# A perceiver block on eight cores: the prologue of its cross attention reordered

## The chip, the cores and the metric

One Trainium2 chip, all 8 cores. Each core computes half of one batch element's 128 latent rows (64 rows), reads its own inputs and exchanges nothing with the others. The metric is the device time of the slowest core, in microseconds (us). Cores 0 to 3 lie on one die, 4 to 7 on the other.

## The reference

`x` is (4, 128, 128), the context `ctx_1024` (4, 2048, 128), with a mask of the context's rows. Six blocks follow each other, each added to `x`; the last four are short tails here. What matters is the first, a cross attention with 16 heads of 64 over 2048 context rows and the 128 latents themselves:

```python
xn = layer_norm(x, g1, b1)                # x: the context
ln_lat = layer_norm(latents, g2, b2)      # latents: _layernorm(x)
q = ln_lat @ Wq
kv = jnp.concatenate([xn, ln_lat], axis=1) @ Wkv
k, v = jnp.split(kv, 2, axis=-1)          # then to 16 heads of 64
weight = jnp.einsum('bhld,bhnd->bhln', q * scale, k * scale)
weight = jnp.where(full_mask[:, None, None, :], weight, neg)
weight = jax.nn.softmax(weight, axis=-1)
out = jnp.einsum('bhln,bhnd->bhld', weight, v)
return out @ Wout
```

It is followed by a causal attention with squared softplus, a mixture of experts, an attention over the raw context, an encoder block, and a second mixture of experts.

## The kernel before

The kernel is written by hand, engine by engine: each of the five queues (TensorE `pe`, ScalarE `act`, VectorE `dve`, GpSimd `pool`, and `sp` for transfers) runs its instructions strictly in the order written, and semaphores join them. There is no planner; lists of steps such as `LATENT_STEPS` and `pass_steps(k)` are walked by each engine in its own loop, and each engine does its share of a step (`mx_step`) in that order.

**How attention is tiled.** Keys and values are never formed. Instead of k = LN(x) Wk the queries are multiplied by the key weights (`Q`, 128 channels wide, a product of `wkT` and `qT`), and the scores are products of Q with the normalised, transposed context. The affine of the layer norms (g, b) goes into small matrices `tt` that are multiplied onto the weights (fills `wk`, `wq`, `wv`, line 468). Column 0 of each normalised row in `xf` is replaced by ones (`key_ones`). Values go the same way over `wvT` and `wvo`. float32 accuracy comes from splitting every operand into a high part (`xTh`, `Qh`, `probh`, copied by ScalarE) and a low part (`xTl`, `Ql`, `probl`, a subtraction on VectorE or GpSimd). There are 4 passes of 4 heads (`NQ`, `QH`), each over 17 tiles of 128 keys (`KT`; tile 16, `CT`, is the latents).

**The prologue**, where the change lies, does this before the first scores: latents normalised twice (lines 1194 to 1206); two halves of the context, 8 tiles each, get statistics (`key_stats`, line 1176), a power on GpSimd for rstd (`key_power`, line 1524), then 8 normalising instructions each on VectorE (`key_normalise`, line 1188); the tiles are transposed on TensorE into three held banks (`held_keys`, line 603) and one more (`key`), and ScalarE copies them out (line 1027). Beside that, TensorE multiplies Wq by `tt` (two `wq` fills), then by the latents (`q`, into `qT`), forms four `wk` fills, and `Q` for the first pass.

**The maxima.** The softmax's maximum is taken ahead of the scores, in single products: 16 `max` steps (one product 128x512, one reduction on VectorE, line 1234) and the latents' `lat` (line 1238), then the negated maxima `nm` (line 1241), which are turned on TensorE (`mT`) and added to a row of Q (`low_row`, from the row `qrow` that ScalarE copied out of Q's bank, line 960). Only then can the first scores run. Between the maxima TensorE does other fills (`BESIDE_MAXIMA`): four `wv` and six `wvo` copies in three fills, each of which waits until ScalarE has copied both setup banks out.

**Banks.** `mx` steps take three PSUM banks in turn: step n of `MX_ORDER` uses bank n mod 3, and TensorE waits in `mx_start` (line 513) until step n - 3 has been read. A `Q` step takes two banks at once. Of `Q` and `key` ScalarE copies the high part and VectorE then subtracts it, which is what frees the bank. The order of the numbers before is: mask 0 to 3, key 4 (latents), q 0, q 1, Q 0 0, Q 0 1, key 3, max 0 to 15, lat, mT, Q 1 0, Q 1 1.

**After the maxima** (the gap): ScalarE writes the high part of the lowered rows (`row_high`, line 414), copies the rows and Qh of the second pass, one more `wvo` fill, and then starts the exponentials (`expo`, line 982) and high parts (`high`, line 988), two to three tiles ahead of TensorE.

**Transfers.** SP issues x, mask, the first half of Wkv (512 KB), the context in two halves of 512 KB, the second half of Wkv, Wout, and then the weights of later blocks; ScalarE issues the constants, the columns and Wq (512 KB).

## Time and profile before

| | |
|---|---|
| median of 3 runs | 261.76 us (261.44 to 262.27) |
| profiled execution | 262.05 us |
| its span, slowest core | 260.3 us (core 6) |
| spans of the cores | 256.0 to 260.3 us |
| busy: TensorE, weight loads | 230.3 us (88%), 166.8 us (64%) |
| busy: VectorE, ScalarE, GpSimd | 177.7 us (68%), 143.1 us (55%), 74.2 us (29%) |
| chain that ended last, by engine | PE 59%, DVE 25%, ACT 7%, DMA 4% |

The span counts from the first to the last instruction of a core; the rest of the execution's time lies around it. PE is TensorE, PEld its weight loads, DVE VectorE, ACT ScalarE, POOL GpSimd, SP the queue of transfers. Busy shares are means over stages with different limits: the page's slices show TensorE at nine tenths or more from some 50 to 165 us, which is attention, and lower and uneven before and after. A matmul's duration in a row has its pipeline's drain in it, so in a run of them starts are closer together than durations. In a timeline row, what stands in brackets is the time for which the engine sat idle before it, and what ended it.

### The profile page before, as it was taken

To read this page: it belongs to the slowest core of one execution; us is meant where nothing else is said; L and a number is where in the kernel's file an instruction comes from. 1 tells how busy PE (TensorE), PEld (TensorE's weight loads), DVE (VectorE), ACT (ScalarE), POOL (GpSimd) and SP (SyncE) were. 2 spreads that over 40 slices of the span, in tenths; PEclk is the share of its full clock that TensorE was granted. 3 is DMA by queue.
4 is the path that set the end of the run, shared out by engine and by line. 5 is a ranking of instruction groups with operands and counts; after the bars stand their busy time and mean duration, and the time that the engine had idled before them with its cause. 6 is when DMAs were issued, how large, how long until landed. Compare 5 with 4: busy or idle time off the path is not lost.

```text
span 260.3 us, 3987 instructions; the slowest of 8 cores (256.0 to 260.3 us)
## 1 busy us (share of the span) xinstructions
PE 230.3 (88%) x1368; PEld 166.8 (64%) x1377; DVE 177.7 (68%) x488; ACT 143.1 (55%) x263; POOL 74.2 (29%) x82
## 2 busy tenths in 40 slices
PE   7298887899999999999999999549989999888994
PEld 2177665588778887688877888326447838454484
DVE  4087969388844897638988999993444852685554
ACT  3258655977689665896658888502362142252020
POOL 4031450334562332423317789000000000000200
PEclk9689999999999999999999999957999999999999
DMA  6989621000000000006400000003000000000000
GB/s 115 297 158 254 233 97 68 0 0 0 0 3 0 3 3 0 1 0 213 132 0 0 4 0 1 0 0 93 0 0 3 4 0 0 0 3 0 0 3 5
DMA packets 6819, 11.00 MB, mean 42 GB/s; under 512 B 752, under 2 KB 4496, under 8 KB 6544
## 3 DMA queue, kind: packets, MB, share of 16 engines
q1 hardware_dynamic: 6368, 10.11, 14.0%
q10 hardware_dynamic: 432, 0.64, 0.9%
q8 instruction: 11, 0.18, 0.3%
q14 instruction: 8, 0.07, 0.1%
HBM read 10.72 MB, written 0.03 MB: 41 GB/s over the span
## 4 chain that ended last, share of the span: by engine, by line
PE 59%; DVE 25%; ACT 7%; DMA 4%; issue 2%; POOL 1%; ACTq 0%; DVEq 0%
PE mx L458 19%; PE ps_o L458 18%; PE ps_s L458 15%; PE setup L458 4%; DMA arena<-in_Wq 4%; DVE w1q L1165 3%; DVE w2q L1165 3%; DVE tern L1153 2%; DVE probl L391 2%; DVE w1q L1167 1%; ACT wvo L930 1%; DVE Ql L1213 1%; ACT prob L982 1%; ACT probh L988 1%; DVE Qh L414 1%
## 5 line engine op out<-in xcount | busy, mean ns | idle before, releaser
L391 POOL TENSOR_TENSOR probl<-prob,probh 128x512 fp32r<-128x512 f32 x40 | 54.2, 1357 | 68.8 <-ACT probh L988 68.3
L988 ACT CAST probh<-prob 128x512 fp32r<-128x512 f32 x68 | 42.2, 621 | 17.6 <-PE ps_o L458 16.0
L982 ACT ACTIVATE prob<-ps_s,maskb 128x512 f32<-128x512 f32 x68 | 46.8, 689 | 8.9 <-PE ps_s L458 8.1
L1234 DVE CUSTOM_DVE_ANT_0 junk<-mx,maskrow 128x512 bf16<-128x512 f32 x64 | 41.5, 687 | 5.6 <-PE mx L458 5.4
L458 PE MATMUL ps_o<-warm 128*128 128x512 bf16 x115 | 32.3, 399 | 1.9 <-POOL warm L1555 1.5
L458 PE MATMUL ps_o<-probl,xh 128*128 128x512 f32 x64 | 27.3, 427 | 6.9 <-DVE probl L391 6.9
L391 DVE TENSOR_TENSOR probl<-prob,probh 128x512 fp32r<-128x512 f32 x28 | 20.2, 724 | 15.5 <-ACT probh L988 15.4
L458 PE MATMUL ps_s<-Ql,xTh 128*128 128x512 f32 x68 | 27.6, 406 | 3.1 <-ACT prob L982 1.9
L458 PE MATMUL mx<-xTh,Qh 128*128 128x512 f32 (+1 forms) x80 | 26.8, 386 | 1.1 <-DVE Ql L1227 0.7
L458 PE MATMUL ps_s<-Qh,xTl 128*128 128x512 f32 x68 | 27.0, 397 | 0.0
L458 PE MATMUL ps_s<-Qh,xTh 128*128 128x512 f32 x68 | 26.8, 394 | 0.0
L1585 POOL TENSOR_TENSOR lrs<-lve,half 64x1 f32<-64x1 f32 (+1 forms) x7 | 3.8, 547 | 80.2 <-DVE lve L1312 80.2
L458 PE MATMUL ps_o<-probh,xl 128*128 128x512 f32 x64 | 26.0, 406 | 0.0
L458 PE MATMUL ps_o<-probh,xh 128*128 128x512 f32 x64 | 25.9, 404 | 0.0
L458 PEld LDWEIGHTS ps_o<-probl,xh 128*128 128x128 f32 x64 | 12.4, 193 | 11.3 <-DVE probl L391 8.3
L458 PEld LDWEIGHTS ps_o<-warm 128*128 128x128 bf16 x124 | 11.2, 101 | 12.3 <-issue 3.8
L458 PEld LDWEIGHTS ps_s<-Ql,xTh 128*128 128x128 f32 x68 | 12.8, 188 | 8.1 <-issue 2.8
L458 PEld LDWEIGHTS mx<-xTh,Qh 128*128 128x128 f32 x80 | 14.2, 188 | 5.6 <-DVE Ql L1227 0.9
L458 PEld LDWEIGHTS ps_s<-Qh,xTh 128*128 128x128 f32 x68 | 12.8, 188 | 3.1
L458 PEld LDWEIGHTS ps_s<-Qh,xTl 128*128 128x128 f32 x68 | 12.8, 188 | 2.5
L458 PEld LDWEIGHTS ps_o<-probh,xh 128*128 128x128 f32 x64 | 12.5, 195 | 2.9
L458 PEld LDWEIGHTS ps_o<-probh,xl 128*128 128x128 f32 x64 | 12.5, 195 | 2.3
(298 smaller groups left out, 376.8 us busy)
## 6 DMA issues: line engine op xcount, KB each, us to landing
w2q<-in_w SPq DMA_DIRECT2D x1, 1152.0 KB, 13.9
arena<-in_Wkv SPq DMA_DIRECT2D x2, 512.0 KB, 10.6
xf<-in_ctx SPq DMA_DIRECT2D x2, 512.0 KB, 11.8
xf<-in_ctxT SPq DMA_DIRECT2D x1, 1024.0 KB, 4.9
wkT<-in_ctx SPq DMA_DIRECT2D x1, 1024.0 KB, 6.3
wsq<-in_squares SPq DMA_DIRECT2D x1, 648.0 KB, 10.9
prob<-in_swiglu_out SPq DMA_DIRECT2D x1, 576.0 KB, 4.2
arena<-in_Wq ACTq DMA_DIRECT2D x1, 512.0 KB, 10.1
```

Source lines behind the costliest of these rows:

```text
L391: eng.tensor_tensor(probl[:, n % 3, :], prob[:, n % 3, :], probh[:, n % 3, :].bitcast(F32), ALU.subtract).then_inc(s_pl[low_engine(n)], 1)
L414: return (eng.copy if k == 0 else eng.tensor_copy)(Qh[0:1, k % 2, :, v, :], low_row[:, v, :, :]).then_inc(m_high, 1)
L458: return pe.matmul(o, l, r, start=start, stop=stop)
L930: ins = act.copy(wvo[:, h0:h0 + 7:2, v, 0:P], tl[:, :].rearrange("p (j d) -> p j d", j=4))
L982: act.activation(prob[:, n % 3, :], ps_s[n % 2][:, :], ACT.Exp, bias=maskb[:, i:i + 1]).then_inc(s_exp, 1)
L988: act.copy(probh[:, n % 3, :], prob[:, n % 3, :]).then_inc(s_ph, 1)
L1153: link(dve.tensor_reduce(s2[:, 0, :], w[:, :].rearrange("p (t d) -> p t d", d=width), AX.X, ALU.add, apply_absolute_value=True))
L1165: ins = dve.tensor_scalar(a, a, s2[:, 1, j:j + 1], MAGIC, ALU.mult, ALU.add)
L1167: ins = dve.tensor_scalar(a, a, -MAGIC, s2[:, 2 if s2 is tern[1] else 0, j:j + 1], ALU.add, ALU.mult)
L1213: dve.tensor_tensor(Ql[0:1, k % 2, :, v, :], low_row[:, v, :, :], Qh[0:1, k % 2, :, v, :].bitcast(F32), ALU.subtract).then_inc(m_rows, 1)
L1234: mx_done(dve.tensor_tensor_reduce(junk[:, MX_NUMBER[step] % MXB, :], mx[:, :], maskrow[:, 512 * c:512 * c + 512], 1.0, -3.0e38, ALU.add, ...
L1585: pool.tensor_tensor(lrs[0:rows, :], lve[0:rows, :], half[0:rows, 0:1], ALU.pow).then_inc(ln_rstd, 1)
```

## The change

- SP's first Wkv transfer is cut to 256 of 1024 columns, and the other 768 come behind the context; ScalarE's Wq goes in two transfers.
- The latents' affine is applied when ScalarE copies the turned latents out (new step `turn`, an activation with a bias and a scale column, into `latT`), and `q` multiplies Wq itself, which drops the two `wq` fills; the scale 1/8 goes into `q`'s copy.
- The step order is: mask, `wk` 0, turn, key 4, q 0, Q 0, `wk` 1 and 2, held keys, key 3, `lat`, maxima 0 to 9, q 1, maxima 10 to 15, Q 1, mT. `wk` 3 goes behind the first maximum, `wv` behind 1, 3, 5, 7, and the three `wvo` fills behind 9, 12, 14. The last `wvo` fill's copies come behind the third exponential.
- Of each half's 8 tiles VectorE normalises 5 (`OWN_TILES`) and ScalarE 3 (`key_part`), over a new column tile `shift`. Columns 1 to 127 only are written, so GpSimd sets column 0 without waiting for them.
- The row copies of Q (`query_row`) leave the step `Q`: for the first pass they stand behind the copy of key 3, for the second behind mT. VectorE waits for them (`k_row`) before it subtracts, since that frees the bank. A second `qrow` lies in the arena.
- The negated maxima are formed in the last `max` step, no longer in `lat`.

The diff, cut to its core (left out: declarations, removed names, the conditions in `setup`, and a few lines of GpSimd and the VectorE queue that follow from the order):

```diff
     keys = [("key", 0, HELD)] if k == 0 else []
-    return ([("Q", k, i) for i in range(2)] + keys + [("max", k, i) for i in range(4 * QH)]
-            + [("lat", k, 0), ("mT", k, 0)])
+    maxima = [("max", k, i) for i in range(4 * QH)]
+    if k == 0:
+        maxima.insert(10, ("q", 0, 1))
+        maxima += [("Q", 1, i) for i in range(2)]
+    return [("Q", k, i) for i in range(2)] + keys + [("lat", k, 0)] + maxima + [("mT", k, 0)]
...
 GAP = 2
-LATENT_STEPS = [("mask", 0, i) for i in range(4)] + [("key", 0, CT // 4)] + [("q", 0, i) for i in range(2)]
+OWN_TILES = 5
+LATENT_STEPS = [("mask", 0, i) for i in range(4)] + [("turn", 0, 0), ("key", 0, CT // 4), ("q", 0, 0)]
...
 BESIDE_MAXIMA = {("max", 0, i): steps for i, steps in
-                 zip((0, 2, 5, 7, 9, 11, 14), [[step] for step in VALUE_FILLS] + [[("wvo", i) for i in WVO_ORDER[j:j + 2]] for j in range(0, MAX_FILLS, 2)])}
-GAP_STEPS = pass_steps(1)[:GAP]
-def fetching():
-    steps = list(GAP_STEPS)
-    for i in range(GAP_FILLS):
-        steps.insert(i + 2, ("wvo", WVO_ORDER[MAX_FILLS + i]))
-    return steps
-MX_ORDER = LATENT_STEPS + pass_steps(0) + GAP_STEPS
+                 zip((0, 1, 3, 5, 7, 9, 12, 14), [[step] for step in KEY_FILLS[KEYS_FIRST:] + VALUE_FILLS]
+                     + [[("wvo", i) for i in WVO_ORDER[j:j + 2]] for j in range(0, MAX_FILLS, 2)])}
+GAP_WVO = [("wvo", i) for i in WVO_ORDER[MAX_FILLS:MAX_FILLS + GAP_FILLS]]
+MX_ORDER = LATENT_STEPS + pass_steps(0)
...
+        def keys_ready(eng, i):
+            if i == CT // 4:
+                eng.wait_ge(k_one, 1)
+                return
+            eng.wait_ge(k_one, 2 + i // 2)
+            eng.wait_ge(k_xf, 2 + i)
+            if i % 2:
+                eng.wait_ge(k_xa, i // 2 + 1)
...
-            return (setup_banks + held)[(n - 1) % 5] if n <= EARLY else setup_banks[n % 2]
+            return setup_banks[n % 2]
...
             sp.dma_start(masku[:, :], A["mask"].rearrange("(p t) -> p t", t=CT)).then_inc(d_mask, 16)
-            sp.dma_start(wkv_sb[:, 0:1024], A["Wkv"][:, 0:1024]).then_inc(d_wk, 16)
+            sp.dma_start(wkv_sb[:, 0:256], A["Wkv"][:, 0:256]).then_inc(d_wk[0], 16)
...
                 sp.dma_start(xf[:, ts, :], A["ctx"].rearrange("(p t) d -> p t d", t=CT)[:, ts, :]).then_inc(d_ctx[j], 16)
+            sp.dma_start(wkv_sb[:, 256:1024], A["Wkv"][:, 256:1024]).then_inc(d_wk[1], 16)
...
                     return
-                if name == "key" and i == CT // 4:
-                    pe.wait_ge(k_one, 1)
+                if name == "turn":
+                    pe.wait_ge(k_xf, 1)
                     pe.wait_ge(d_con, 16)
+                if name == "key":
+                    keys_ready(pe, i)
...
                 if name == "q":
-                    tl_wait_done(pe, setup_fill("wq", i))
+                    pe.wait_ge(d_wq[i], 16)
                 if name == "q" and i == 0:
-                    pe.wait_ge(k_lat, 1)
-                if name == "Q" and i == 0 and k == 0:
-                    mx_wait_done(pe, ("q", 0, 1))
+                    mx_wait_done(pe, ("turn", 0, 0))
+                if name == "Q" and i == 0 and k in (0, 2):
+                    mx_wait_done(pe, ("q", 0, k // 2))
...
                     tl_wait_done(pe, setup_fill("wk", k))
-                if name == "max" and i == 0:
-                    mx_wait_done(pe, ("Q", k, 1))
+                if name == "lat":
+                    pe.wait_ge(k_h, high_count(("Q", k, 1)))
+                if name == "lat" and k == 0:
+                    mx_wait_done(pe, ("key", 0, CT // 4))
...
                         c = 4 * i + j
-                        last = mm(mx[:, P * j:P * j + P], wq2[:, P * c:P * c + P], latT[:, :])
+                        last = mm(mx[:, P * j:P * j + P], wq_sb[:, P * c:P * c + P], latT[:, :])
...
             keep_warm(9)
-            for step in LATENT_STEPS[:-2]:
+            for step in LATENT_STEPS[:4]:
                 mx_step(step)
-            for step in QUERY_FILLS:
-                setup(*step)
-            for step in LATENT_STEPS[-2:]:
+            setup(*KEY_FILLS[0])
+            for step in LATENT_STEPS[4:]:
                 mx_step(step)
-            for step in KEY_FILLS:
-                setup(*step)
...
                 mx_step(step)
+            for step in KEY_FILLS[1:KEYS_FIRST]:
+                setup(*step)
...
                     setup(*fill)
-            for step in fetching():
-                mx_step(step) if len(step) == 3 else setup(*step)
+            for step in GAP_WVO:
+                setup(*step)
...
                 mx = mx_of(step)
-                if name == "key":
+                if name == "turn":
+                    act.wait_ge(d_cols, 16)
+                    mx_read(act, step)
+                    mx_done(act.activation(latT[:, :], mx[:, 0:P], ACT.Identity, bias=cols[:, 3:4], scale=cols[:, 1:2]), step)
+                elif name == "key":
...
                     mx_read(act, step)
-                    if i == CT // 4:
-                        act.copy(latT[:, :], mx[:, 0:P]).then_inc(k_lat, 1)
...
                     mx_read(act, step)
-                    mx_done(act.copy(qT[:, 4 * i:4 * i + 4, :].rearrange("p c q -> p (c q)"), mx[:, :]), step)
+                    mx_done(act.mul(qT[:, 4 * i:4 * i + 4, :].rearrange("p c q -> p (c q)"), mx[:, :], 1.0 / DH ** 0.5), step)
...
                     mx_read(act, step)
-                    if k:
-                        mx_wait_done(act, ("mT", k - 1, 0))
-                    act.copy(qrow[:, i:i + 3:2, :, :].rearrange("o j v q -> o v j q"),
-                             mx[0:1, :].rearrange("o (v j q) -> o v j q", v=2, j=2))
...
                              mx[:, :].rearrange("p (v j q) -> p v j q", v=2, j=2)).then_inc(k_h, 1)
+                    if k > 1:
+                        query_row(step)
...
+            def query_row(step):
+                name, k, i = step
+                if k > 1:
+                    mx_wait_done(act, ("mT", k - 2, 0))
+                act.copy(qrow[k % 2][:, i:i + 3:2, :, :].rearrange("o j v q -> o v j q"),
+                         mx_of(step)[0:1, :].rearrange("o (v j q) -> o v j q", v=2, j=2)).then_inc(k_row, 1)
+            def key_part(j):
+                act.wait_ge(k_shift, j + 1)
+                for t in range(8 * j + OWN_TILES, 8 * j + 8):
+                    ins = act.activation(xf[:, t, 1:P], xf[:, t, 1:P], ACT.Identity, bias=shift[:, t:t + 1], scale=rstd[:, t:t + 1])
+                ins.then_inc(k_xa, 1)
...
                 ts = slice(4 * j, min(4 * j + 4, KT))
-                act.wait_ge(k_one, 2 + j // 2 if j < 4 else 1)
+                keys_ready(act, j)
...
             act.dma_start(cols[:, :], A["cols"]).then_inc(d_cols, 16)
-            act.dma_start(wq_sb, A["Wq"]).then_inc(d_wq, 16)
+            for j in range(2):
+                act.dma_start(wq_sb[:, 512 * j:512 * j + 512], A["Wq"][:, 512 * j:512 * j + 512]).then_inc(d_wq[j], 16)
...
             act.copy(conb[:, :], con[:, 0:P + R]).then_inc(c_id, 1)
-            for step in LATENT_STEPS[:-2]:
+            for step in LATENT_STEPS[:4]:
                 mx_step(step)
-            for step in QUERY_FILLS:
-                setup(*step)
-            for step in LATENT_STEPS[-2:]:
+            setup(*KEY_FILLS[0])
+            for step in LATENT_STEPS[4:]:
                 mx_step(step)
-            for step in KEY_FILLS:
-                setup(*step)
+            key_part(0)
...
                 mx_step(step)
+            for step in KEY_FILLS[1:KEYS_FIRST]:
+                setup(*step)
+            key_part(1)
...
                 act.copy(xTh[:, 512 * i:512 * i + 512], held[i][:, :]).then_inc(k_th, 1)
-            for step in pass_steps(0)[2:-1]:
+            mx_step(("key", 0, HELD))
+            for i in range(2):
+                query_row(("Q", 0, i))
+            done = 0
+            for step in pass_steps(0)[4:-1]:
                 mx_step(step)
-            for j, steps in enumerate(BESIDE_MAXIMA.values()):
-                for step in steps:
-                    setup(*step)
-                if j < 5:
-                    key_high(j)
+                for fill in BESIDE_MAXIMA.get(step, []):
+                    setup(*fill)
+                if step in BESIDE_MAXIMA and done < 5:
+                    key_high(done)
+                    done += 1
             mx_step(pass_steps(0)[-1])
-            for step in fetching():
-                mx_step(step) if len(step) == 3 else setup(*step)
+            for i in range(2):
+                query_row(("Q", 1, i))
...
                     high(n)
+            for step in GAP_WVO:
+                setup(*step)
...
+                c = slice(8 * j + OWN_TILES, 8 * j + 8)
                 dve.wait_ge(k_rstd, 3 + j)
-                for t in range(8 * j, 8 * j + 8):
-                    ins = dve.tensor_scalar(xf[:, t, :], xf[:, t, :], mv[:, t, 0:1], rstd[:, t:t + 1], ALU.subtract, ALU.mult)
-                ins.then_inc(k_xf, 1)
+                dve.scalar_tensor_tensor(shift[:, c], mv[:, c, 0], -1.0, rstd[:, c], ALU.mult, ALU.mult).then_inc(k_shift, 1)
+                for t in range(8 * j, 8 * j + OWN_TILES):
+                    ins = dve.tensor_scalar(xf[:, t, 1:P], xf[:, t, 1:P], mv[:, t, 0:1], rstd[:, t:t + 1], ALU.subtract, ALU.mult)
+                    if t in (8 * j + 3, 8 * j + OWN_TILES - 1):
+                        ins.then_inc(k_xf, 1)
...
                     qh, ql = (a[:, k % 2, i:i + 3:2, :, :].rearrange("p j v q -> p v j q") for a in (Qh, Ql))
+                    dve.wait_ge(k_row, 2 * k + i + 1)
...
                                                      1.0, -3.0e38, ALU.add, ALU.max, mxs[:, hh, c:c + 1]), step)
+                    if i < 4 * QH - 1:
+                        return
+                    mx_wait_done(dve, step)
+                    mx_wait_done(dve, ("lat", k, 0))
+                    if k:
+                        mx_wait_done(dve, ("mT", k - 1, 0))
+                    dve.tensor_reduce(nm[:, :], mxs[:, :, :], AX.X, ALU.max, negate=True).then_inc(m_nm, 1)
...
                     mx_done(dve.tensor_reduce(mxs[:, :, 4], mx[:, :].rearrange("p (h k) -> p h k", h=QH), AX.X, ALU.max), step)
-                    mx_wait_done(dve, step)
-                    mx_wait_done(dve, ("max", k, 4 * QH - 1))
-                    dve.tensor_reduce(nm[:, :], mxs[:, :, :], AX.X, ALU.max, negate=True).then_inc(m_nm, 1)
...
                     mx_read(dve, step)
+                    dve.wait_ge(k_row, 2 * k + 2)
...
                     for v in (1, 0):
-                        ins = dve.tensor_tensor(low_row[:, v, :, :], qrow[:, :, v, :],
+                        ins = dve.tensor_tensor(low_row[:, v, :, :], qrow[k % 2][:, :, v, :],
```

## Rows read from the trace of the kernel before

**Rows 1.** Spans and granted clock of the cores.
```profile
core 0: 256.0 us, clock 0.980
core 6: 260.3 us, clock 0.967
```

**Rows 2.** Chain that ended last, core 6: start us, us, what.
```profile
1.66 10.14 DMA arena<-in_Wq
...
44.89 0.96 ACT wvo L930 x2
```

**Rows 3.** DMA issues on core 6: count, KB each, median us to landing.
```profile
arena<-in_Wkv SPq DMA_DIRECT2D x1, 512.0 KB, 10.0
xf<-in_ctx SPq DMA_DIRECT2D x1, 512.0 KB, 11.4
xf<-in_ctx SPq DMA_DIRECT2D x2, 512.0 KB, 11.8
```

**Rows 4.** VectorE's timeline (start us, us, what) and one row of waits.
```profile
13.57 1.65 DVE L1181 BATCH_NORM_STATS2 stats<-xf 128x6 f32<-128x128 f32 x8 [6.48 <-DMA xf<-in_ctx]
...
18.63 4.19 DVE L1192 TENSOR_SCALAR xf<-xf,mv,rstd 128x128 f32<-128x128 f32 x16
...
39.03 0.69 DVE L1238 TENSOR_REDUCE mxs<-mx 128x4 f32<-128x512 f32 x1
39.76 0.17 DVE L1241 TENSOR_REDUCE nm<-mxs 128x4 f32<-128x20 f32 x1
...
DVE junk L1234 <- PE mx L458: 2.3, 3, 1.1
```

**Rows 5.** GpSimd's timeline: rstd of the second half.
```profile
18.80 1.75 POOL L1527 TENSOR_TENSOR rstd<-veps,half 128x8 f32<-128x8 f32 x1 [0.98 <-DVE veps L1186]
```

**Rows 6.** ScalarE's timeline, core 6.
```profile
22.51 0.57 ACT L962 CAST Qh<-mx 128x512 fp32r<-128x512 f32 x1
...
26.70 0.30 ACT L973 CAST xh<-xf 128x128 fp32r<-128x128 f32 x1
...
35.57 1.08 ACT L930 COPY wvo<-setup 128x512 f32<-128x512 f32 x2 [0.79 <-PE setup L458]
...
42.89 0.57 ACT L960 COPY qrow<-mx 1x512 f32<-1x512 f32 x1
...
45.76 0.67 ACT L982 ACTIVATE prob<-ps_s,maskb 128x512 f32<-128x512 f32 x1
```

**Rows 7.** TensorE's timeline, core 6, as far as the first scores.
```profile
7.31 0.33 PE L564 MATMUL mx<-con,xf 128*128 128x128 f32 x1 [0.26 <-POOL xf L1531]
11.84 3.77 PE L458 MATMUL setup<-arena,tt 128*128 128x512 f32 x4 [4.21 <-DMA arena<-in_Wq]
15.42 2.04 PE L458 MATMUL mx<-latT,early 128*128 128x128 f32 x16
...
24.82 0.50 PE L458 MATMUL mx<-xTh,Qh 128*128 128x512 f32 x1 [0.68 <-DVE Ql L1227]
...
28.90 1.03 PE L458 MATMUL setup<-tt,arena 128*128 128x256 f32 x4
...
30.23 1.03 PE L458 MATMUL setup<-tt,arena 128*128 128x256 f32 x4
...
36.79 1.16 PE L458 MATMUL setup<-arena 64*128 64x128 f32 x16 [0.33 <-ACT wvo L930]
...
43.24 0.47 PE L458 MATMUL ps_s<-Ql,xTh 128*128 128x512 f32 x1 [0.24 <-DVE Ql L1213]
...
43.78 0.39 PE L458 MATMUL ps_s<-Qh,xTh 128*128 128x512 f32 x1
```

**Rows 8.** Stretches of core 6: length, busy us of each engine, clock, DMA share, GB/s.
```profile
8.00:9.00 1.00, 0.00 (x0) 0.00 (x0) 0.00 (x0) 0.40 (x3) 0.00 (x0) 0.82 0.99 320
...
15.00:16.00 1.00, 1.00 (x6) 0.58 (x5) 0.93 (x11) 0.36 (x1) 0.00 (x0) 0.77 0.55 136
```

**Rows 9.** TensorE's timeline on core 0, the same products as at 11.84 above.
```profile
8.67 1.98 PE L458 MATMUL setup<-arena,tt 128*128 128x512 f32 x4 [1.14 <-DMA arena<-in_Wq]
```

More of the change, by code:

```diff
@@ L61 @@
 QUIET = {"rel", "scale", "steps", "clip", "scaled"}
-QUERY_FILLS = [("wq", i) for i in range(2)]
 KEY_FILLS = [("wk", i) for i in range(4)]
 VALUE_FILLS = [("wv", i) for i in range(4)]
-EARLY = len(QUERY_FILLS + KEY_FILLS)
+KEYS_FIRST = 3
 TURNS = ([("ff", 0)] + [("bias", i) for i in range(3)] + [("w1T", 0), ("bias", 3), ("w2T", 0)]
          + [(w, i) for i in range(1, 5) for w in ("w1T", "w2T")])
-SETUP_FILLS = QUERY_FILLS + KEY_FILLS + VALUE_FILLS + [("wvo", i) for i in WVO_ORDER[:MAX_FILLS + GAP_FILLS]] + [s for s in SETUP_STEPS if s[0] not in QUIET] + TURNS
+SETUP_FILLS = KEY_FILLS + VALUE_FILLS + [("wvo", i) for i in WVO_ORDER[:MAX_FILLS + GAP_FILLS]] + [s for s in SETUP_STEPS if s[0] not in QUIET] + TURNS
 assert len(SETUP_SLOTS) <= TILES
@@ L200, in build @@
         early = sb("early", [P, FE * P])
-        wq2 = early[:, 0:H * DH]
         qT = early[:, H * DH:H * DH + 8 * P].rearrange("p (c q) -> p c q", c=8)
@@ L231, in build @@
         rstd = sb("rstd", [P, KT])
+        shift = sb("shift", [P, CT])
         xs = sb("xs", [P, P])
@@ L283, in build @@
         d_con = sem("constants_loaded")
-        d_wk, d_wq = sem("key_weights_loaded"), sem("query_weights_loaded")
+        d_wk = [sem("first_key_weights_loaded"), sem("key_weights_loaded")]
+        d_wq = [sem(f"query_weights_loaded{j}") for j in range(2)]
         d_w0 = sem("value_and_output_weights_loaded")
@@ L467, in setup @@
                     tl_wait_done(pe, before[-1])
-                if i == 0 and name in ("wk", "wq", "wv"):
-                    pe.wait_ge(*{"wk": (d_wk, 16), "wq": (d_wq, 16), "wv": (d_w0, 32)}[name])
-                    if name == "wq":
-                        pe.wait_ge(c_tt, 1)
-                    if name == "wk":
-                        pe.wait_ge(c_tt, 2)
+                if name == "wk" and i < 2:
+                    pe.wait_ge(d_wk[i], 16)
+                if name == "wk" and i == 0:
+                    pe.wait_ge(c_tt, 2)
+                if name == "wv" and i == 0:
+                    pe.wait_ge(d_w0, 32)
                 if name in ("wk", "wv"):
@@ L561, in mx_step @@
                     mx_start(n)
-                if name == "key":
+                if name == "turn":
+                    last = pe.transpose(mx[:, 0:P], xf[:, CT, :], ident)
+                elif name == "key":
                     for t in range(4 * i, min(4 * i + 4, KT)):
@@ L1273, in held_low @@
                 dve.tensor_tensor(xTl[:, c], held[i][:, :], xTh[:, c].bitcast(F32), ALU.subtract).then_inc(k_tl, 1)
-            for step in pass_steps(0)[:-1]:
+            for step in pass_steps(0)[:-3]:
                 mx_step(step)
@@ L1282, in _ @@
             held_low(HELD - 1)
-            for step in GAP_STEPS:
+            for step in pass_steps(0)[-3:-1]:
                 mx_step(step)
@@ L1564, in _ @@
             key_power(1)
-            pool.wait_ge(k_xf, 1)
+            pool.wait_ge(mx_full, MX_NUMBER["turn", 0, 0] + 1)
             key_ones(slice(CT, KT))
@@ L1568, in _ @@
                 key_power(2 + j)
-            for j in range(2):
-                pool.wait_ge(k_xf, 2 + j)
                 key_ones(slice(8 * j, 8 * j + 8))
```

19 lines of the change are left out of this document (8 added, 11 removed).

## The prediction

> **What bounds the kernel now.** I read the cores first: the span runs from 256.0 us on core 0 to 260.3 us on core 6 [rows 1]. The metric takes the slowest core, so everything below is core 6; its profiled execution took 262.05 us against a span of 260.3 us, so 1.75 us lie around the span, and the median of the three runs is 261.76 us. Then I read the chain that ended last. It goes through the load of Wq [rows 2], four products of Wq on TensorE at half clock (3.77 us) [rows 7], the query and key products, the maxima, and the copies that ScalarE makes before the first exponential [rows 2]. Behind the first exponentials TensorE is busy nearly without a gap until attention ends; of the change only the order of some row copies reaches that part. So the question is only how much earlier or later the pipeline of scores starts, and its mark is the first exponential, which starts at 45.76 us [rows 6].
>
> I use one more clock: time since the first half of the context landed, which is when VectorE starts its statistics, 13.57 us [rows 4]. All "at +x" below are on it. Before: normalising starts at +5.06 (18.63), the second half's rstd is ready at +6.98 (18.80 + 1.75 on GpSimd) [rows 4, 5], the first maximum's product starts at +11.25 (24.82) [rows 7], the negated maxima are ready at +26.36 (39.93) [rows 4], the first exponential starts at +32.19.
>
> **The transfers.** SP's queue now carries only 128 KB of Wkv before the context instead of 512 KB. Before, Wkv's half and Wq, issued side by side on two queues, landed 10.0 and 10.1 us after their issue, at 11.6 and 11.8, and the context's first half, 11.4 after its issue, just ahead of 13.57 [rows 2 to 4]: 512 KB in 1.7 us, 300 KB per us. Taking 384 KB from ahead of it gives 384 / 300 = **-1.3 us**. Bounds: no gain at all, if the slowest DMA engine sets the landing whatever is queued; and -1.5, since the new first half has 706 KB ahead of and in it on its own queue, where 578 KB took until 11.6. I take -1.35, near the second end, as the two queues finished their equal loads together. The second half must land within 2.6 us of the first to stay hidden; it came some 1.3 us behind (the halves took 11.4 us and, by the median of both of 11.8, about 12.2, with issues 0.5 apart) [rows 3]. The rest of Wkv comes behind it; it is first needed at +3.9, and has 2.2 MB ahead of and in it as the context's second half had before, so it lands by about +2.7. SP issues one DMA more and ScalarE one more (0.45 us each); the mask's products wait on GpSimd past that, and the value weights, first used at +14.7, have some 10 us to spare.
>
> The skill's rule beside this: the Trainium skill (DMA: Bandwidth & Descriptors, Queues, rings and completion order) says that each DMA engine takes turns between SP's and ScalarE's queues at packet boundaries. The two equal loads that land 0.16 us apart agree with it.
>
> **The query path.** Gone are two Wq fills (3.77 us at half clock) and their copies; they were level with the context's path on core 6, so alone they give nothing. New: a transpose of the latents, an affine copy, and q0. Those are early, but the product Q needs the third bank, which VectorE frees after the latent keys' low part, queued behind the first half's statistics: at +2.7. TensorE stands there, with two key-weight fills queued behind, and ends them at +5.6 to +8.2 by its clock. ScalarE wants the second at +7.9, so at worst this costs 0.3.
>
> **ScalarE becomes the path.** Its order is: three affine tiles, two Qh copies, two key-weight copies, three affine tiles, three held-key copies, one key copy, and only then the first query row. Two 128x512 copies of 0.59 take 1.08, so one repeats each 0.48 to 0.49 us [rows 6]. No row shows an affine with both scale and bias columns. One column adds 0.09 us to a 128x512 copy (0.67 of the exponential against 0.57); a 128x128 copy from SBUF is 0.30 [rows 6]; so a tile is 0.30 + 2 x 0.09 = 0.48, overlapping the next by 0.09 as copies do: 0.39, three in 1.26. Bounds per tile: 0.21 (columns free, overlap kept) to 0.48 (no overlap), six tiles: -1.1 to +0.5. Sum from the shift ready at +5.25: 1.26 + 0.96 + 0.96 + 1.26 + 4 x 0.48 + 0.57 = **+12.2**. The five tiles that VectorE keeps per half end at +8.5, before 9.25 as was, and hidden below this.
>
> **The added wait.** VectorE's low part of Q now waits for that row, though it has been idle since +8.5. Behind it on VectorE: the second low part, the fourth keys' low part, the latents' maxima, all sixteen maxima. TensorE's latents product waits for its bank (+12.9), and its first maximum for the next bank (+13.5 against +11.25): **+2.25**.
>
> **The maxima.** TensorE sets this stage, not VectorE. VectorE waited for its products 2.3 us in three places [rows 4]; a fill and two maxima repeat in 1.33 us (28.90 to 30.23) [rows 7]. Fill 0.87, maximum 0.23. The fourth key fill is new here: **+0.87**. From the first maximum to the fourth value fill there were 8 x 0.23 + 3 x 0.87 = 4.45 of work in 5.41 us; the 0.96 of stalls was the wait for the fourth keys' low part, now out of the way: **-0.96**. From that fill to the last Wvo fill (30.23 to 36.79) the stage waits for ScalarE's two copies after each fill (1.08 us) [rows 6, 7]. Into one of those turns comes q1: 8 products, half of 2.04 [rows 7], whose 0.6 us copy queues behind ScalarE's Wvo copies and holds the bank of the third maximum behind it, which the next Wvo fill follows: 0.6 + 0.1 = **+0.72**. The latents' maxima are no longer at the end: one reduction of 0.61 [rows 4], **-0.61**. Negated maxima: 2.25 + 0.87 - 0.96 + 0.72 - 0.61 = **+2.27**, at +28.6.
>
> **The gap.** From them to the first exponential it was 5.83 us. TensorE's scores start 3.31 after them (43.24) [rows 7], their three products end after another 0.93: 4.3. The rest was ScalarE, with two row copies, two Qh copies (42.89 onwards) and two Wvo copies (0.96) ahead of the exponential [rows 2, 6]. Qh now goes beside the maxima, Wvo behind the third exponential, and the rows end with the scores: 4.3, **-1.53**. The moved Wvo copies delay the fourth exponential by 0.96; by the old order its tile has over 1 us before TensorE takes it, so I cost them at nothing (0.96 if that cover is gone).
>
> With the clock untouched: -1.35 + 2.27 - 1.53 = -0.61.
>
> **The clock.** On core 6 TensorE finished its sparse early work at 7.6, the granted clock fell at 8.6 (a mean of 0.82 over the microsecond from 8), and was full again at 15.5 (0.77 from 15), 3.7 us after dense work resumed at 11.84 [rows 7, 8]. Four products of one kind took 3.77 us there and 1.98 on core 0, which had idled for only 1.14 and kept its clock [rows 9]. In the changed kernel TensorE has only 12 to 16 transposes between +8.2 and +10.4, then idles for 2.5 us until +12.9, just ahead of the stage that it bounds. I expect the clock to fall in or behind this lull and to stay at half for one stretch like the 3.7 us: half of it lost, less a little that VectorE's waits cover: **+1.7**. Bounds: nothing (clock kept, as on core 0), and 3.4, if it takes two such stretches to return.
>
> [...]
>
> **Sum.** -0.61 + 1.7 = +1.1: 262.05 becomes 263.15, and in terms of the median, 261.76 + 1.1 = **262.8 us**. Chance 0.40, own range 262.0 to 263.7.
>
> **Rivals.** (1) The clock holds, because the lull is split by transposes and the first products: -0.61, **261.15 us**. For it: core 0 kept the clock over 1.14 us. Against: 2.5 us is twice that, and four cores with late transfers must all be spared. It decides from the point where the lull no longer lowers the clock. Chance 0.24. (2) ScalarE's affine tiles are as cheap as plain copies and the clock holds: -0.61 - 1.1 - 0.15 for the transfers = -1.9, **259.9 us**, faster. This is the case on the other side, and its place is ScalarE's queue from +5.25 to +12.2: it decides once a tile costs under 0.25 us. Against: columns cost time in the exponential's row. Chance 0.16. (3) The change does not do what it says for the transfers: the context lands when it did, since its landing follows the slowest DMA engine. Then nothing pays for ScalarE's longer path: 1.1 + 1.35 = +2.45, **264.2 us**. For it: on core 6 other transfers had already moved while Wkv was still landing. Chance 0.20.
>
> **How the numbers follow.** About 0.3% (0.8 us) is what a measurement of this kernel can tell from no change. Faster than 260.97: rival 2, and nearly half of rival 1 with its spread of a microsecond, and a few hundredths of the forecast: 0.30. Within: the rest of rival 1 and the forecast's lower part: 0.30. Slower than 262.55: the forecast's larger part and rival 3: 0.40. The range takes in rivals 1 and 3 and most of 2: 259.5 to 264.6.
>
> **What would show each step.** Statistics start on core 6 near 12.2 us (transfers). ScalarE's six affines at 0.48 us each, and the first query row ending near +12.2; VectorE idle before its first low part, released by that row (the added wait). The latents' product near +12.9. A granted clock of half in the 4 us behind it (clock); if it is full throughout, rival 1. One maximum waiting behind q1. The first exponential 4.3 us behind the negated maxima. Total: it starts near 46.9 us. The forecast is wrong most of all if the clock holds, or if VectorE's wait for the row turns out shorter.

## The result, and the profile after

The changed kernel took 264.73 us (median of 10 runs, 263.82 to 265.75), the kernel before 262.08 us (10 runs): a ratio of 1.0096, 95% interval 1.0069 to 1.0122. It is slower by 2.65 us, where +1.1 was forecast from the median then known (261.76). 264.73 itself lies 0.13 us above the range of 259.5 to 264.6; the ratio applied to 261.76 gives 264.3, inside it, at its upper end. One of the ten runs of the kernel before took 278.82 us in a slower state that some executions fall into whatever the kernel, and ratios here and below leave such runs out. The profiled execution took 265.75 us, with a span of 263.6 us on core 2, against 260.3 on core 6 before [rows 1]. It was the slowest of the ten, 1.0 us above their median, so what follows explains more than the medians differ by.

VectorE's timeline on core 2 (start us, us, what), the marks that answer to [rows 4]:

```profile
12.83 1.65 DVE L1214 BATCH_NORM_STATS2 stats<-xf 128x6 f32<-128x128 f32 x8 [5.47 <-DMA xf<-in_ctx]
...
25.54 1.29 DVE L1264 TENSOR_TENSOR Ql<-mx,Qh 128x512 fp32r<-128x512 f32 x2 [4.26 <-ACT qrow L983]
...
43.95 0.17 DVE L1279 TENSOR_REDUCE nm<-mxs 128x4 f32<-128x20 f32 x1
```

The context's first half landed 0.74 us earlier than on core 6 before. VectorE then stood 4.26 us for the first query row, which ScalarE copies (`qrow`). The negated maxima were ready at +31.29 on the clock since landing (43.95 + 0.17 - 12.83), against +26.36 before.

ScalarE's timeline on core 2, which answers to [rows 6]:

```profile
18.08 1.26 ACT L990 ACTIVATE xf<-xf,shift,rstd 128x127 f32<-128x127 f32 x3 [3.56 <-DVE shift L1225]
19.25 1.04 ACT L970 CAST Qh<-mx 128x512 fp32r<-128x512 f32 x2
20.19 0.59 ACT L935 COPY wkT<-setup 128x512 f32<-128x512 f32 x1
21.33 0.59 ACT L935 COPY wkT<-setup 128x512 f32<-128x512 f32 x1 [0.55 <-PE setup L468]
21.81 1.26 ACT L990 ACTIVATE xf<-xf,shift,rstd 128x127 f32<-128x127 f32 x3
22.97 1.05 ACT L1054 CAST xTh<-ps_s 128x512 fp32r<-128x512 f32 x2
23.92 0.59 ACT L1054 CAST xTh<-ps_o 128x512 fp32r<-128x512 f32 x1
24.39 0.61 ACT L961 CAST xTh<-mx 128x512 fp32r<-128x512 f32 x1
24.87 1.05 ACT L983 COPY qrow<-mx 1x512 f32<-1x512 f32 x2
...
48.45 0.69 ACT L1007 ACTIVATE prob<-ps_s,maskb 128x512 f32<-128x512 f32 x1 [0.27 <-PE ps_s L468]
...
51.52 1.07 ACT L939 COPY wvo<-setup 128x512 f32<-128x512 f32 x2
```

This is the queue that the prediction summed: three affines in 1.26 us, as forecast, and from the first of them on no pause except 0.55 us for the second key-weight fill. The first exponential starts 2.69 us later than at 45.76 before. The last line is the pair of Wvo copies that was moved behind the third exponential.

TensorE's timeline on core 2, which answers to [rows 7]:

```profile
15.70 2.08 PE L468 MATMUL mx<-early,wkT 64*128 64x128 f32 x16 [1.81 <-DVE xTl L1258]
...
26.38 1.07 PE L468 MATMUL mx<-xTh,Qh 128*128 128x128 f32 x5 [2.43 <-DVE Ql L1264]
27.29 1.41 PE L468 MATMUL setup<-tt,arena 128*128 128x256 f32 x4
28.92 1.91 PE L468 MATMUL setup<-tt,arena 128*128 128x256 f32 x4
...
38.75 0.49 PE L468 MATMUL mx<-xTh,Qh 128*128 128x512 f32 x1 [0.22 <-ACT early L967]
```

The latents' product starts behind a lull of 2.43 us, and one fill of four products then takes 1.91 us, where it took 1.03 before. The stretches of core 2, and of core 7 in the same execution (length, busy us of PE, PEld, DVE, ACT, POOL, granted clock, DMA share, GB/s), as [rows 8]:

```profile
24.00:26.00 2.00, 0.00 (x0) 0.00 (x0) 0.46 (x1) 1.92 (x5) 0.00 (x0) 1.00 0.96 224
26.00:28.00 2.00, 1.62 (x8) 1.46 (x9) 2.00 (x5) 0.00 (x0) 0.00 (x0) 0.95 1.08 375
28.00:30.00 2.00, 2.00 (x6) 1.57 (x5) 1.33 (x5) 0.78 (x2) 0.40 (x1) 0.50 0.78 302
30.00:32.00 2.00, 2.00 (x7) 1.62 (x7) 0.59 (x1) 1.10 (x2) 0.05 (x1) 0.70 0.08 26
```

```profile
28.00:30.00 2.00, 2.00 (x10) 1.70 (x9) 1.61 (x7) 1.47 (x4) 0.87 (x2) 1.00 0.60 233
```

The single row is of core 7. On core 2 the clock was full when the dense work began, fell to half (1.2 GHz) during it, and came back in the stretch from 30. On core 7 it held. The stage from the first product to the end of the negated maxima took 17.74 us on core 2 (26.38 to 44.12) and 16.08 on cores 0 and 7, which both stayed at full clock in it; the other six all ran part of it at half, core 4 the most (18.99 us).

Below, "landing" is the start of VectorE's statistics; "the row" is the start of the first low part of Q, which waits for the first query row, and "first product" that of TensorE's first product of the maxima (the latents' in the changed kernel), both counted from landing; "stage" runs from the first product to the negated maxima's end, "gap" from there to the first exponential, "tail" from there to the end of the span. All are from the timelines.

| us | landing | first product | stage | gap | tail |
|---|---|---|---|---|---|
| before, core 6 | 13.57 | +11.25 | 15.11 | 5.83 | 214.5 |
| after, core 2 | 12.83 | +13.55 | 17.74 | 4.33 | 215.1 |
| difference | -0.74 | +2.30 | +2.63 | -1.50 | +0.6 |

The differences add up to +3.3, which is what the span of the profiled pair grew by (260.3 to 263.6).

### The profile page after: what moved, and what is told of

It reads as the page before. It is cut to its first block, busy times and chain, and to the rows that moved or that the text cites. A ratio compares the mean times of both kernels' runs of the same rounds, so it can differ in the third digit from the quotient of the medians.

```text
span 263.6 us, 4001 instructions; the slowest of 8 cores (258.3 to 263.6 us)
## 1 busy us (share of the span) xinstructions
PE 232.4 (88%) x1365; PEld 169.8 (64%) x1374; DVE 176.5 (67%) x484; ACT 144.4 (55%) x267; POOL 74.1 (28%) x82
## 4 chain that ended last, share of the span: by engine, by line
PE 58%; DVE 25%; ACT 7%; DMA 4%; issue 3%; POOL 1%; SPq 0%; DVEq 0%; ACTq 0%
PE mx L468 19%; PE ps_o L468 17%; PE ps_s L468 14%; PE setup L468 5%; DVE w1q L1198 5%; DMA xf<-in_ctx 4%; DVE tern L1186 2%; DVE probl L400 2%; DVE w1q L1200 1%; DVE Ql L1249 1%; ACT prob L1007 1%; ACT probh L1013 1%; DVE Qh L423 1%; DVE w2q L1198 1%; DVE arena L1513 1%
## 5 line engine op out<-in xcount | busy, mean ns | idle before, releaser
L468 PE MATMUL mx<-xTh,Qh 128*128 128x512 f32 (+1 forms) x80 | 28.1, 401 | 3.2 <-DVE Ql L1264 2.4
L468 PEld LDWEIGHTS ps_o<-warm 128*128 128x128 bf16 x124 | 11.2, 101 | 12.3 <-issue 3.8
```

The source lines that it names most:

```text
L468: return pe.matmul(o, l, r, start=start, stop=stop)
```

## The experiments

Each kernel is the changed one with the edit shown, unless said otherwise; ratios are to the kernel before, run on the same chip in turn. A core is called cold where TensorE's clock was at half in a part of the stage.

**1. Products in the lull.** Ten bf16 products of the warm-up kind go into a free bank ahead of the latents' product. (`keep_warm` gets the bank as a second argument.) They change nothing of what is computed, here and below.

```diff
+                if step == ("lat", 0, 0):
+                    tl_wait_done(pe, 2)
+                    keep_warm(10, setup_banks[0])
                 mx_step(step)
```

> The changed kernel with ten products of zeros (128x512 bf16, into a free setup bank) between the fourth keys' transposes and the latents' product, where TensorE idles for 2.4 us. Clock theory (half clock in the maxima costs 1.65 us on the cores that have it: 18.6 against 16.9 us from the first low part of Q to the negated maxima): all eight cores run that stage at full clock in 16.9 to 17.0 us, and the slowest core gains about 1.6: 264.7 becomes 263.1 to 263.3, some 0.4% above before. Rival, that the stage is longer by its work alone (one fill and one query step more): the stage stays at 18.5 us and the time at 264.7. If the filler overruns, the stage starts up to 0.3 us later.

Ratio 1.0017 (0.9996 to 1.0037); all eight cores had the full clock in the stage, which took 16.07 to 16.09 us on each. Core 2, TensorE and then a stretch:

```profile
24.29 2.11 PE L468 MATMUL setup<-warm 128*128 128x512 bf16 x9
26.66 1.07 PE L468 MATMUL mx<-xTh,Qh 128*128 128x128 f32 x5 [0.26 <-DVE Ql L1267]
...
28.67 1.03 PE L468 MATMUL setup<-tt,arena 128*128 128x256 f32 x4
```

```profile
28.00:30.00 2.00, 2.00 (x11) 1.72 (x10) 1.61 (x5) 1.06 (x3) 0.46 (x1) 1.00 0.89 333
```

The product waits for the same row as before, only the lull is filled, and the fill is back at 1.03 us. Filling the lull kept the clock, and that takes back most of the slowdown: 0.8% of 1.0%. The profiled executions of the other kernels say the same: where the lull of 2.0 to 2.4 us is there (the changed kernel and experiments 3, 4, 5, 6 and 9) 40 of 48 cores were cold, where it is filled or gone (1, 2, 7, 10 and 11) 3 of 40.

**2. The query rows earlier on ScalarE.** They are copied right behind Q's high part, ahead of the key-weight copies.

```diff
-                    if k > 1:
+                    if k != 1:
                         query_row(step)
...
-            for i in range(2):
-                query_row(("Q", 0, i))
```

> The changed kernel with the first pass's two row copies back beside the Qh copies, so that VectorE's low parts of Q no longer wait for the fourth keys' copy. Theory of the added wait: low parts start at +7.5 to +8.5 after the context's landing instead of +12.0 to +13.2; TensorE does the latents' product and the first maximum straight behind the transposes, near +11 to +11.5, so the lull is under 1 us and the clock mostly stays; ScalarE's keys come 0.96 later. The negated maxima come 1 us earlier on cores that were warm and 2.5 on cores that were cold: 262.5 to 263.5. Rival, ScalarE's sum is the bound and the wait only shows it: row copies moved from behind to ahead of the key copies change nothing, 264.7, or 0.5 worse as the keys come later.

Ratio 0.9963 (0.9934 to 0.9993). The row came at +8.35 to +8.37 on five cores (the latest at +9.09), the first product at +11.16 on them, and the clock held on seven cores. VectorE on core 7:

```profile
19.94 1.28 DVE L1262 TENSOR_TENSOR Ql<-mx,Qh 128x512 fp32r<-128x512 f32 x2
24.04 0.69 DVE L1256 TENSOR_TENSOR xTl<-mx,xTh 128x512 fp32r<-128x512 f32 x1 [2.81 <-ACT xTh L961]
```

The low part of Q waits for nothing now; VectorE's idle time moved behind it, to the fourth keys. TensorE takes the latents' product straight behind the transposes, so of the 3.7 us that the row gains the first product gains 1.7, and the stage is 0.45 longer (16.53 on the warm cores), as the fourth keys come later. The edit takes away the wait and the lull together, so experiment 1's gain is in it. Where the rows stand in ScalarE's order decided the sign of the whole change; it came out faster than the 262.5 that was expected at best.

**3. q1 ahead of the context's path.**

```diff
-        maxima.insert(10, ("q", 0, 1))
...
-LATENT_STEPS = [..., ("key", 0, CT // 4), ("q", 0, 0)]
+LATENT_STEPS = [..., ("key", 0, CT // 4), ("q", 0, 0), ("q", 0, 1)]
```

> The changed kernel with the second half of the queries (q 1) back beside q 0 in the early steps, out of the maxima. Theory: in the maxima it costs 0.7 us, since its copy holds a bank behind ScalarE's two copies; early it runs where TensorE waits. From the first low part of Q to the negated maxima 16.2 instead of 16.9 us on cores at full clock, and the median goes from 264.7 to 264.0. Rival, it is hidden behind the copies' turn of 2.4 us: no change. If Wq's second half lands late it holds Q back, and the first low part starts later than +13.

Ratio 1.0063 (1.0031 to 1.0095). The one core at full clock had a stage of 15.06 us against 16.08: q1 costs 1.02 there, not 0.72. The other seven ran cold. The interval overlaps that of the changed kernel (1.0069 to 1.0122), so the gain is seen in the trace and not in the time.

**4. The Wvo copies of the gap later.** They stand at the eighth tile of ScalarE's loop.

> The changed kernel with ScalarE's two copies of the last Wvo fill not behind the third exponential but ahead of its work for tile 8. I had costed them at nothing. After the result: TensorE's scores of the sixth tile start 8.28 us after the first exponential against 7.42 before. Theory: that 0.86 is those two copies in ScalarE's filling pipeline, and goes: 264.7 becomes 263.9, span less first exponential 215.0 becomes 214.3 or so. Rival: it comes from the new order of the latents' step in the loop, and stays: 264.7.

The tail fell to 214.2 to 214.8 on the eight cores, from 214.8 to 215.2. The total did not show it: 1.0103 (1.0054 to 1.0152), six runs, seven of eight cores cold again. So the mechanism is seen in the trace and not in the time. The start of the scores of TensorE's seventh tile (the "sixth" of the expectation, which counts from 0), in the changed kernel on core 2 and here on core 1:

```profile
56.73 0.40 PE L468 MATMUL ps_s<-Ql,xTh 128*128 128x512 f32 x1
```

```profile
55.26 0.39 PE L468 MATMUL ps_s<-Ql,xTh 128*128 128x512 f32 x1
```

That is 8.28 us behind the first exponential in the changed kernel, 7.47 with this edit (first exponential at 47.79), and 7.42 before. The scores of the fifth and sixth tiles start at the same distance in both (3.6 and 5.6 us): there the cover under which the moved copies were costed at nothing holds, and at the seventh it is used up. On the mean of the eight cores the tail is 0.5 us shorter.

**5. The latents' steps ahead of VectorE's statistics.** Q's bank is then free before the context lands.

```diff
-            key_stats(0)
             for step in LATENT_STEPS:
                 mx_step(step)
+            key_stats(0)
```

> The changed kernel with VectorE's subtraction of the latent keys ahead of the first half's statistics, so that the bank that Q needs is free before the context lands. Theory: where the first low part of Q starts later than +12.04 after the context's landing (12.5 to 13.2 on four of eight cores), it is because TensorE did Q and two key fills at half clock behind that wait and ScalarE stood before its second key copy; all cores come to +12.0 to 12.1, and the slowest gains 0.3 to 0.8: 264.7 becomes 264.2. Rival: the wait for Wkv's rest sets it, and the spread stays at 12.0 to 13.2. The clock may fall as often as before in the maxima, so the total is expected within noise of 264.2.

Ratio 1.0083 (1.0055 to 1.0111). The row came at +11.83 to +11.94 on six cores, at +12.27 and +13.31 on two (on the second the fills waited 2.62 us for the rest of Wkv): before the edit +12.04 was the earliest and +13.17 the latest. Yet all eight cores ran part of the maxima at half clock, for 3.4 to 6.0 us. The gain on the queue does not show in the time, whose interval is level with the changed kernel's. Whether the edit itself cost the clock on the two cores that had held it is not shown.

**6. The transfers of before in the changed kernel.** Wkv's 512 KB as one transfer ahead of the context, Wq as one.

> The changed kernel with the transfers of before: Wkv's first half whole and ahead of the context, Wq in one. Theory: 384 KB ahead of the context cost 1.3 us, so the statistics start 1.0 to 1.5 us later on the mean of the eight cores (10.4 becomes 11.5 to 11.9) and on the slowest, and nothing else changes: 264.7 becomes 266.0. Rival, the landing follows the slowest DMA engine whatever is queued: mean start unchanged within 0.5 us, and 264.7.

Ratio 1.0179 (1.014 to 1.0219): against the changed kernel's 1.0096 the new order is worth 0.8%, some 2.2 us. Landings were 11.10 to 13.97 with a mean of 12.50, against 8.49 to 12.83 with a mean of 10.38. The last of them, core 1:

```profile
13.97 1.64 DVE L1212 BATCH_NORM_STATS2 stats<-xf 128x6 f32<-128x128 f32 x8 [6.51 <-DMA xf<-in_ctx]
```

Q was later too, as its weights came with the whole: the row at +12.65 to +14.70. So the 2.2 us are landing and Q's weights together. The profiled executions of all kernels here agree on the landing: with the old transfers (three of them) the cores' mean was 12.3 us and that of the last core 13.9, with the new (ten) 10.8 and 12.1. The rival in which the landing doesn't depend on what is ahead of it falls.

**7. The parts together**, edits 2 to 5 in one kernel, ScalarE taking Q ahead of its affines, with eight warm-up products ahead of the key-weight fills and six behind them.

> The changed kernel with five places mended at once: row copies beside Qh, both ahead of ScalarE's first three affines, q 1 early, the latent keys' subtraction ahead of the statistics, the Wvo copies at tile 8, and 14 filler products ahead of the key fills and the held keys. Theory: from the context's landing, fourth keys copied at +10.7, first maximum of TensorE near +10.4 to 10.7, stage 15 to 15.5 us, negated maxima at +25.7 to 26.3 against 31 as changed and 26.4 to 27.6 before, first exponential 4.33 behind, and 0.6 less behind that: with a landing 1.3 us earlier than before the total is 258.5 to 259.5, 1.0 to 1.3% under before. Rival, that the row copies were the only fault that mattered: as the run with these alone, 261.9.

260.03 us, ratio 0.9881 (0.9834 to 0.9928). The row at +8.15 to +8.17, the stage 15.25 to 15.54, the clock full in it on all cores. The first product still scattered from +9.06 to +11.69. On the latest of these, core 0, the eight warm-up products took 2.94 us just ahead of the key-weight fills, and cores 0 and 1 had the longest spans; experiments 10 and 11 follow from that.

**8. The kernel before with fourteen warm-up products** ahead of its query path.

```diff
             for step in LATENT_STEPS[:-2]:
                 mx_step(step)
+            keep_warm(14)
```

> The kernel before with 14 filler products behind the latent keys' transpose, where TensorE waits for Wq, and nothing else. Theory: on the cores whose Wq lands late the two Wq fills run at full clock, 2.0 instead of 3.8 us, and the first low part of Q starts at +9.2 to 9.5 as on the early cores instead of 9.6 to 10.8; the slowest core gains 0.3 to 1.5: 262.3 becomes 261.3. Rival: the context's path was level with it, so the gain is under 0.3. On the early cores the filler can cost up to a microsecond, which the slowest core does not show.

Ratio 0.995 (0.9927 to 0.9973). The row came at +9.15 to +9.17 on seven cores, where late-landing cores had +9.55 to +10.81. The two Wq fills ran at full clock also behind a load that came late, as on core 7:

```profile
12.51 1.98 PE L458 MATMUL setup<-arena,tt 128*128 128x512 f32 x4 [0.88 <-DMA arena<-in_Wq]
```

The kernel before had itself been paying 0.5% for a cold TensorE on its query path, on the very cores that ended last. The reordered kernel has to be measured against that as well: experiment 2's 0.9963 is no faster than this.

**9. Six tiles a half on VectorE**, two instead of three affines on ScalarE (`OWN_TILES = 6`).

> The changed kernel with six tiles of each half normalised on VectorE and two on ScalarE (five and three as changed). Theory: ScalarE's queue from +5.25 to the first row copy sets the first low part of Q, so two affines less take 2 x 0.39 = 0.78 off: +11.3 instead of +12.04 on the cores with the clean start; VectorE's half ends 0.26 later each, at +8.8, hidden. All that follows moves with it: 264.7 becomes 263.9. Rival: the held keys' transposes or VectorE's tiles are level with it, and the low part moves by under 0.3.

Ratio 1.0032 (0.9998 to 1.0066). The row at +11.34, from +12.04: -0.70 for two tiles less at 0.39 us each. Six of the eight cores were cold all the same. The ratio fell by 0.6%, some 1.7 us, where 0.8 us was expected; what the rest is stays open.

**10 and 11. What the warm-up products of 7 do.** The same kernel without any, and with only the six ahead of the held keys.

> The kernel with the five mends, without its 14 filler products. The fillers ran over on two cores whose Wkv came late there (first maximum at +11.5 to 11.7 instead of +9.1) and these were the slowest. If the clock holds without them, as it did on seven of eight cores with the row copies alone: first maximum at +9.1 to +10.5 on all, 259.0. Rival: without them the clock falls on some cores in or ahead of the maxima, 1.65 us each, and the slowest shows it: 260.5 to 261.

> The same with six fillers only, between the key fills and the held keys' transposes. Theory: they cover the wait for the normalised tiles and cannot hold back the key fills; the clock is full in the maxima on all cores, the first maximum at +9.1 to +10.5 also where Wkv comes late: 259.0, 0.4% under the version with 14. Rival: the late cores pay half of the fillers as long as the clock is low there, and it is level with 260.0.

Without: 259.89 us, 0.989 (0.9848 to 0.9932), two cores cold for 3.0 and 1.7 us of the stage. With six: 259.32 us, 0.9886 (0.9841 to 0.9932), none cold. The intervals overlap, so the products' share of the gain is not told apart in the time; the clock on the two cores is. The last kernel's slowest core, 2, VectorE and then TensorE:

```profile
20.09 1.28 DVE L1263 TENSOR_TENSOR Ql<-mx,Qh 128x512 fp32r<-128x512 f32 x2
...
37.40 0.17 DVE L1278 TENSOR_REDUCE nm<-mxs 128x4 f32<-128x20 f32 x1
```

```profile
18.08 1.24 PE L467 MATMUL ps_o<-warm 128*128 128x512 bf16 x5
22.05 0.93 PE L467 MATMUL mx<-xTh,Qh 128*128 128x128 f32 x5
```

Its landing was at 11.92, so the row is at +8.17, the first product at +10.13 and the reduction to the negated maxima starts at +25.48, 5.64 us earlier than in the changed kernel (43.95 - 12.83 = 31.12). It beats both, by 1.1% the kernel before, and by some 0.6% the kernel before with its own warm-up products (experiment 8).

## Why the prediction was right in direction and short in size

The steps, with what core 2 showed against the forecast for core 6:

| step of the prediction | forecast | measured |
|---|---|---|
| transfers, landing | 12.22 (-1.35) | 12.83 (-0.74); mean of eight cores -1.4; last core, mean of ten executions, 12.1 |
| ScalarE's row ends | +12.2 | +12.6 (24.87 + 0.59 - 12.83) |
| latents' product | +12.9 | +13.55 |
| product to negated maxima, clock aside | 15.7 | 16.08 (cores 0 and 7) |
| clock | +1.7 | +1.66 (17.74 - 16.08) |
| gap | 4.3 (-1.53) | 4.33 (-1.50) |
| tail (the Wvo copies) | 0 | +0.6 |

The forecast's span was 260.3 + 1.1 = 261.4; measured 263.6. The rows make up the 2.2: 0.6 landing, 0.65 first product, 0.4 stage, 0.6 tail. In the medians the shortfall is 1.5 (2.65 against 1.1), about what the last three make up without the landing.

**Held.** The added wait set the first product (VectorE idle for 4.26 us, released by the row). Affine tiles cost 0.48 us, 0.39 when repeated. Where nothing held ScalarE's queue up, the first low part of Q started at +12.04 (cores 1 and 3), 0.1 behind the row's end. The Trainium skill (ScalarE: Activation LUTs, What ACT_TABLE_LOAD costs) gives each per-column operand of an activation as about 93 ns; the trace agrees: the forecast added 2 x 0.09 to a plain copy of 0.30, and the six tiles measured 0.484 each. On core 2 the clock fell and cost what was said: one stretch, half lost. On cores 3 and 4 it stayed at half for 6.8 us and cost 1.9 and 2.9, toward the bound of 3.4. That the lull costs the clock was an argument then; experiment 1 shows it. The rival in which the clock holds was the state of two of eight cores, and not of the slowest.

**Failed: "at worst this costs 0.3".** This was the second key-weight fill behind Q's bank wait, and it cost up to 1.1. Q's product began at +2.87 (15.70 on core 2, idle 1.81 for the latent keys' low part), and the fills ran at half clock, eight products in this:

```profile
17.71 3.58 PE L468 MATMUL setup<-tt,arena 128*128 128x256 f32 x8
```

ScalarE waited 0.55 us for the second, and on cores 0, 4 and 7 the row came at +12.9 to +13.17, up to 1.1 later than on cores 1 and 3 (on core 4 the fills had also waited 0.56 for Wkv's rest). The prediction had the fills' end at +8.2 at the latest; on core 2 it was +8.5 (17.71 + 3.58 - 12.83). Experiment 5 takes out the bank wait and gives +11.83 to +11.94 on six cores.

**Failed: "I cost them at nothing (0.96 if that cover is gone)".** The Wvo copies cost about 0.5 us of the tail (experiment 4), inside the bound that was given and not in the sum. The prediction looked at the fourth tile's cover, and the time was lost at the seventh.

**Failed, but not in the sum: the two Wq fills that "alone give nothing".** Experiment 8 takes only the cold clock of the query path away and gains 0.5%. In the kernel before, core 6 had its first product 0.75 us and its negated maxima 1.13 us later than the cores whose Wq had landed early (+11.25 and +26.36 against +10.50 and +25.23 on core 0). The forecast is not off by this, as in the changed kernel ScalarE's queue sets the first product.

**Failed in size: q1 "+0.72"**, 1.02 by experiment 3: it accounts for 0.3 of the 0.4 us of the stage.

**The landing** held in size. The mean gain, 1.4 us, is close to the 1.35 taken, and experiment 6 puts the mean landing back by 2.1 us. That the last core had gained only 0.74 is the chance of this pair of executions: over all profiled executions the last core gained 1.8, and landed at 12.1 where 12.22 was forecast. The upper end of the range came from one rival, late transfers with the rest as forecast; what happened was that three terms each missed the same way by 0.4 to 0.65. That the time came out at the range's upper end, and not beyond it, is owed to that rival, and is in part luck.

What stays open: why the clock held on cores 0 and 7, whose TensorE had the same lull (2.43 us) and the same work behind it. The lull is also not all of it: on core 3 the clock was already falling when the lull began at 19.6 us (a mean of 0.74 from 19 to 20), behind transposes that had stood 0.4 to 0.9 us apart, and experiment 2 has one cold core without a lull. Also open is how much of experiment 4's 0.5 us would be seen in the time.

## What to carry to other kernels

When work is moved onto an engine's queue, write the queue out to the first instruction for which another engine stands idle, and ask if that one can go ahead of the moved work: here the copies of Q's rows, moved from behind the keys to right behind Q's high part, turned +1.0% into -0.4%. A shorter chain that leaves TensorE idle just ahead of the stage that it bounds can lose more in clock than it wins; ten products into a free bank kept the clock on all eight cores. Ask the same of the kernel before: fourteen such products made it 0.5% faster without any reordering. "Hidden" must be checked at every consumer behind the moved work, not only at the first. A profile is one execution: before a term is blamed on it, see where that execution lies among the others.

## What was unexpected of the hardware

**Landings scatter between cores with one program.** In one execution of the changed kernel the first half of the context landed at 8.49 us on core 6 and at 12.83 on core 2; in the one before, core 6 was the last (13.57). Which core is last changes with the execution, so a forecast for "core 6" is one for the late end of a distribution; that end itself moved between 11.45 and 12.83 us in the ten profiled executions with the new transfers.

**A small transfer near the head of its queue could be slow.** Wkv's first 128 KB had only x and the mask (66 KB) ahead of them on SP's queue. On core 2 they landed 7.9 us after the issue, close to the 8.1 us of 256 KB on ScalarE's; on the other seven cores it was 4.3 to 5.6 us (DMA issues, core 2 and last core 1: count, KB, median us to landing):

```profile
arena<-in_Wq ACTq DMA_DIRECT2D x1, 256.0 KB, 8.1
arena<-in_Wkv SPq DMA_DIRECT2D x1, 128.0 KB, 7.9
...
arena<-in_Wkv SPq DMA_DIRECT2D x1, 128.0 KB, 4.3
```

On the slowest cores of the two executions a quarter of the bytes saved a fifth of the time (10.0 before [rows 3]). On core 2 the query path thus started later than its size suggests.

**On core 2 the clock fell under dense work.** It was still full while TensorE idled (1.00 from 24 to 26) and a mean of 0.95 from 26 to 28, and stood at half from 28 to 30, well inside the work behind the lull. The row of the idle stretch itself shows nothing; the loss is in the stage behind it. On core 4 it fell inside the lull, from 20.9 to 23.3 us, and came back only in the stretch from 28:

```profile
22.00:24.00 2.00, 0.67 (x3) 0.70 (x4) 1.51 (x3) 0.87 (x2) 0.00 (x0) 0.71 0.99 317
...
28.00:30.00 2.00, 2.00 (x7) 1.58 (x7) 0.64 (x3) 1.10 (x2) 0.01 (x1) 0.58 0.00 0
```
